# The norm guard as a third tuple of the aggregate, and all sums of the third attention ahead of the last value products

### What does this kernel compute?

```python
def _layernorm(x, axis=-1, eps=1e-05):
    m = jnp.mean(x, axis=axis, keepdims=True)
    v = jnp.var(x, axis=axis, keepdims=True)
    return (x - m) / jnp.sqrt(v + eps)

x = x + L0_xattn(_layernorm(x), ctx); x = x + L0_ffn(_layernorm(x))   # experts, top 2 of 8
x = x + L1_xattn(_layernorm(x), ctx); x = x + L1_ffn(_layernorm(x))   # experts, top 2 of 8
x = x + L2_xattn(_layernorm(x), ctx); x = x + L2_ffn(_layernorm(x))   # 8-bit quantised
x = x + L3_xattn(_layernorm(x), ctx); x = x + L3_ffn(_layernorm(x))   # linear attention; experts
# L2_xattn: 16 heads of 8, causal:
scores = where(causal, q @ k.T * 8 ** -0.5, -inf); attn = softmax(scores); out = (attn @ v) @ Wo.T
# L3_xattn has two norms more inside, over 512 columns, with the same eps
```

### Which lines change?

The statistics tile `bn` gets room for a third tuple (count, mean, M2) in three variants. GpSimd fills it once at the start: count 0, mean 0, M2 = D times eps (for n = 1 another eps, for the 512-wide norm INNER times eps). `bn_aggr` then reads 9 numbers instead of 6, and the variance that it writes already holds eps. The instruction that added eps is gone for n = 0 to 5, 7 and for the output norm; GpSimd's power reads the variance directly. For n = 1 the second, differently shifted value stays one instruction. Four small GpSimd instructions are new at the start, and VectorE waits for them before the first norm. In the third attention `values(r)` is split into `sums(r)` and `products(r)`, and the order on TensorE is changed.

```diff
-        bn = sb("bn", [T, 6])
+        EPS_TUPLES = [EPS, EPS ** 2 / (1.0 + EPS)]
+        bn = sb("bn", [T, 3, 9])
...
-                nc.gpsimd.tensor_tensor(rstd[:, n:n + 1], veps[:, n:n + 1], neghalf[:], ALU.pow).then_inc(rstd_ready, 1)
+                nc.gpsimd.tensor_tensor(rstd[:, n:n + 1], mv[:, n, 1:2], neghalf[:], ALU.pow).then_inc(rstd_ready, 1)
...
+                shifted = mv3[:, 1, 1:2] if k else ve3[:, 0:1]
+                nc.gpsimd.tensor_tensor(rs3[:, k:k + 1], shifted, neghalf[:], ALU.pow).then_inc(rs3_ready, 1)
...
+            nc.gpsimd.memset(bn[:, :, 6:9], 0.0).then_inc(shifts_made, 1)
+            pool.wait_ge(shifts_made, 1)
+            for k, m2 in enumerate((D * EPS_TUPLES[0], D * EPS_TUPLES[1], INNER * EPS_TUPLES[0])):
+                nc.gpsimd.memset(bn[:, k, 8:9], m2).then_inc(shifts_made, 1)
...
-                link(nc.vector.bn_stats(bn[:], src))
-                link(nc.vector.bn_aggr(mv[:, n], bn[:]))
+                stats = bn[:, 1] if n == 1 else bn[:, 0]
+                link(nc.vector.bn_stats(stats[:, 0:6], src))
+                shifted = nc.vector.bn_aggr(mv[:, n], stats)
...
+                shifted.then_inc(veps_ready, 1)
+                dve.wait_ge(veps_ready, n + 1 if n < 6 else n)
                 if n == 5:
                     nc.vector.tensor_scalar(xn[:, n], src, mv[:, n, 0:1], None, ALU.subtract).then_inc(xn_ready, 1)
-                    nc.vector.tensor_scalar(veps[:, n:n + 1], mv[:, n, 1:2], EPS, None, ALU.add).then_inc(veps_ready, 1)
                     return
-                shift = EPS ** 2 / (1.0 + EPS) if n == 1 else EPS
-                nc.vector.tensor_scalar(veps[:, n:n + 1], mv[:, n, 1:2], shift, None, ALU.add).then_inc(veps_ready, 1)
...
-                link(nc.vector.bn_stats(bn3[:, 1], o3))
-                link(nc.vector.bn_aggr(mv3[:, 1], bn3[:, 1]))
-                nc.vector.tensor_scalar(ve3[:, 1:2], mv3[:, 1, 1:2], EPS, None, ALU.add).then_inc(ve3_ready, 1)
+                link(nc.vector.bn_stats(bn[:, 2, 0:6], o3))
+                nc.vector.bn_aggr(mv3[:, 1], bn[:, 2]).then_inc(ve3_ready, 1)
+                dve.wait_ge(ve3_ready, 2)
...
+            dve.wait_ge(shifts_made, 4)
             attention(0)
...
                     less_maxima(1)
                     less_maxima(2)
-                    values(0)
+                    sums(0)
                     less_maxima(3)
-                    values(1)
-                    values(2)
-                    values(3)
+                    sums(1)
+                    products(0)
+                    sums(2)
+                    products(1)
+                    sums(3)
+                    products(2)
+                    products(3)
```

More of the change, by code:

```diff
@@ L123, in build @@
         log_gain = sb("log_gain", [128, 1])
-        bn = sb("bn", [T, 6])
+        EPS_TUPLES = [EPS, EPS ** 2 / (1.0 + EPS)]
+        bn = sb("bn", [T, 3, 9])
         mv = sb("mv", [T, 8, 2])
-        veps = sb("veps", [T, 9])
+        veps = sb("veps", [T, 1])
         rstd = sb("rstd", [T, 9])
@@ L234, in build @@
         lno = half_diff[:]
-        bn3 = sb("bn3", [T, 2, 6])
         mv3 = sb("mv3", [T, 2, 2])
@@ L252, in build @@
         dchain, pchain = sem("dchain"), sem("pchain")
+        shifts_made = sem("shifts_made")
         x_ready, mv_ready, xn_ready, xnT_ps, xnT_ready = [sem(n) for n in (
@@ L396, in deviation @@
                 pool.wait_ge(veps_ready, n + 1 if n < 6 else n)
-                nc.gpsimd.tensor_tensor(rstd[:, n:n + 1], veps[:, n:n + 1], neghalf[:], ALU.pow).then_inc(rstd_ready, 1)
+                nc.gpsimd.tensor_tensor(rstd[:, n:n + 1], mv[:, n, 1:2], neghalf[:], ALU.pow).then_inc(rstd_ready, 1)
             def deviation3(k):
                 pool.wait_ge(ve3_ready, k + 1)
-                nc.gpsimd.tensor_tensor(rs3[:, k:k + 1], ve3[:, k:k + 1], neghalf[:], ALU.pow).then_inc(rs3_ready, 1)
+                shifted = mv3[:, 1, 1:2] if k else ve3[:, 0:1]
+                nc.gpsimd.tensor_tensor(rs3[:, k:k + 1], shifted, neghalf[:], ALU.pow).then_inc(rs3_ready, 1)
             nc.gpsimd.memset(ones[:], 1.0).then_inc(ones_made, 1)
@@ L470, in _ @@
             pool.wait_ge(x_ready, 1)
-            link(nc.gpsimd.tensor_tensor(rstd[:, 8:9], veps[:, 8:9], neghalf[:], ALU.pow))
+            link(nc.gpsimd.tensor_tensor(rstd[:, 8:9], veps[:], neghalf[:], ALU.pow))
             link(nc.gpsimd.tensor_scalar(xres[:, 0], x[:], mv[:, 1, 0:1], rstd[:, 8:9], ALU.subtract, ALU.mult))
@@ L758, in layer_norm @@
                 src = out_of(n // 2) if n in (1, 3, 5) else x[:]
-                link(nc.vector.bn_stats(bn[:], src))
-                link(nc.vector.bn_aggr(mv[:, n], bn[:]))
+                stats = bn[:, 1] if n == 1 else bn[:, 0]
+                link(nc.vector.bn_stats(stats[:, 0:6], src))
+                shifted = nc.vector.bn_aggr(mv[:, n], stats)
                 if n == 6:
+                    link(shifted)
                     nc.vector.tensor_scalar(xn[:, n], x[:], mv[:, n, 0:1], None, ALU.subtract).then_inc(xn_ready, 1)
-                    link(nc.vector.tensor_scalar(ve3[:, 2:3], mv[:, n, 1:2], EPS, EPS, ALU.add, ALU.mult))
+                    link(nc.vector.tensor_scalar(ve3[:, 2:3], mv[:, n, 1:2], EPS, None, ALU.mult))
                     return
+                shifted.then_inc(veps_ready, 1)
+                dve.wait_ge(veps_ready, n + 1 if n < 6 else n)
                 if n == 5:
                     nc.vector.tensor_scalar(xn[:, n], src, mv[:, n, 0:1], None, ALU.subtract).then_inc(xn_ready, 1)
-                    nc.vector.tensor_scalar(veps[:, n:n + 1], mv[:, n, 1:2], EPS, None, ALU.add).then_inc(veps_ready, 1)
                     return
-                shift = EPS ** 2 / (1.0 + EPS) if n == 1 else EPS
-                nc.vector.tensor_scalar(veps[:, n:n + 1], mv[:, n, 1:2], shift, None, ALU.add).then_inc(veps_ready, 1)
                 if n == 1:
-                    nc.vector.tensor_scalar(veps[:, 8:9], mv[:, 1, 1:2], EPS, None, ALU.add).then_inc(mv_ready, 1)
+                    nc.vector.tensor_scalar(veps[:], mv[:, 1, 1:2], EPS_TUPLES[0] - EPS_TUPLES[1], None, ALU.add).then_inc(mv_ready, 1)
                     residual(0)
@@ L1321, in less_maxima, with onto, sums @@
                     last.then_inc(st_ps, 1)
-                def values(r):
+                def onto(dst, r, s, left):
+                    tile, h = slice(TILE * s, TILE * (s + 1)), HG * r + s
+                    return mm(dst[tile], left, Ex[:, T * h:T * (h + 1)], start=r == 0, stop=True, skip_group_check=True)
+                def sums(r):
                     if r == 0:
@@ L1328, in values @@
                         pe.wait_ge(exp_ready, g + r + 1)
-                    def onto(dst, s, left, first):
-                        tile, h = slice(TILE * s, TILE * (s + 1)), HG * r + s
-                        return mm(dst[tile], left, Ex[:, T * h:T * (h + 1)], start=first, stop=True, skip_group_check=True)
                     for s in range(HG):
@@ L1336, in values, with products @@
                             pe.wait_ge(head_exp_ready, s + 1)
-                        last = onto(sums_at(K), s, Oz[:, TILE * r:TILE * (r + 1)], r == 0)
+                        last = onto(sums_at(K), r, s, Oz[:, TILE * r:TILE * (r + 1)])
                     if r == GR - 1:
                         last.then_inc(sums_done, 1)
+                def products(r):
                     for s in range(HG):
-                        last = onto(values_at(K), s, Vz[:, TILE * (HG * r + s):TILE * (HG * r + s + 1)], r == 0)
+                        last = onto(values_at(K), r, s, Vz[:, TILE * (HG * r + s):TILE * (HG * r + s + 1)])
                     if r == GR - 1:
                         last.then_inc(av_done, 1)
+                def values(r):
+                    sums(r)
+                    products(r)
                 if K < 2:
```

### Where does the old version spend its time?

How to read it: one execution, slowest core, us unless ns; L and a number is a source line. 1 busy time by engine, 2 the same in 40 slices (tenths; PEclk the granted TensorE clock), 3 DMA queues, 4 the chain that set the end, 5 groups by cost and what they waited for, 6 DMA issues and landing times.

```text
span 119.8 us, 2795 instructions; the slowest of 8 cores (118.6 to 119.8 us)
## 1 busy us (share of the span) xinstructions
PE 109.4 (91%) x1049; PEld 96.2 (80%) x1049; DVE 71.2 (59%) x254; ACT 62.9 (53%) x184; POOL 27.1 (23%) x54
## 2 busy tenths in 40 slices
PE   6979997999999999996999989979889898999992
PEld 6958885999987799784799957667879686999991
DVE  1358377534658788565389984977763865322151
ACT  4024813575438899892177276742800652575640
POOL 5139926283003000200860006201001012000000
PEclk9999999999999999999999999999999999999999
DMA  1789999999999999820000000000000000000000
GB/s 41 122 225 190 257 247 306 323 369 314 257 335 327 319 316 327 354 96 0 0 0 5 3 0 3 5 0 0 0 0 5 0 0 0 0 5 3 0 0 25
DMA packets 4048, 14.31 MB, mean 119 GB/s; under 512 B 577, under 2 KB 1730, under 8 KB 3394
## 3 DMA queue, kind: packets, MB, share of 16 engines
q1 hardware_dynamic: 4034, 14.13, 38.5%
HBM read 14.06 MB, written 0.07 MB: 118 GB/s over the span
## 4 chain that ended last, share of the span: by engine, by line
PE 63%; DVE 17%; ACT 7%; issue 4%; DMA 4%; POOL 1%; SPq 1%; POOLq 0%; DVEq 0%
PE bank L1545 16%; PE bank L1564 12%; PE bank L1332 5%; ACT hs L558 5%; PE bank L1457 5%; PE bank L1471 4%; DMA params<-params_in 4%; PE bank L1295 2%; DVE rinv L876 2%; DVE negmb L867 2%; PE bank L1319 1%; ACT early L624 1%; PE bank L1439 1%; PE bank L1250 1%; POOL rs L401 1%
## 5 line engine op out<-in xcount | busy, mean ns | idle before, releaser
L1545 PE MATMUL bank<-xnT,moe 128*128 128x128 f32 x160 | 21.8, 278 | 0.3 <-DVE xnT L786 0.3
L1457 PE MATMUL bank<-ones 128*128 128x128 f32 x132 | 19.8, 296 | 1.1 <-POOL ones L403 1.1
L1545 PEld LDWEIGHTS bank<-xnT,moe 128*128 128x128 f32 x160 | 19.5, 192 | 0.7 <-DVE xnT L786 0.7
L1457 PEld LDWEIGHTS bank<-ones 128*128 128x128 f32 x132 | 18.4, 213 | 1.1 <-POOL ones L403 1.1
L659 ACT ACTIVATE hs<-bank,moe 128x128 f32<-128x128 f32 x48 | 13.9, 368 | 8.3 <-PE bank L1545 8.3
L1564 PE MATMUL bank<-moe,hs 128*128 128x128 f32 x120 | 16.6, 278 | 0.0
L1564 PEld LDWEIGHTS bank<-moe,hs 128*128 128x128 f32 x120 | 14.8, 192 | 0.4
L397 POOL TENSOR_TENSOR rstd<-veps,neghalf 128x1 f32<-128x1 f32 x7 | 3.9, 557 | 38.4 <-DVE veps L772 32.6
L1019 DVE SCALAR_TENSOR_TENSOR acc<-bank,wgt,acc 128x128 f32<-128x128 f32 x16 | 5.6, 349 | 10.2 <-PE bank L1564 10.1
L512 ACT ACTIVATE early<-bank 128x384 f32<-128x384 f32 (+2 forms) x10 | 4.8, 480 | 5.2 <-PE bank L1713 1.7
L1471 PE MATMUL bank<-early 128*128 128x128 f32 x48 | 6.6, 281 | 0.0
(11 more groups left out here) (328 smaller groups left out, 217.9 us busy)
## 6 DMA issues: line engine op xcount, KB each, us to landing
moe<-moe_in SPq DMA_DIRECT2D x4, 1028.0 KB, 16.6
moe<-moe_in SPq DMA_DIRECT2D x4, 768.0 KB, 18.4
moe<-moe_in SPq DMA_DIRECT2D x4, 514.0 KB, 12.4
params<-params_in SPq DMA_DIRECT2D x1, 1100.0 KB, 11.6
params<-params_in SPq DMA_DIRECT2D x1, 802.0 KB, 8.4
params<-params_in SPq DMA_DIRECT2D x1, 768.0 KB, 10.4
params<-params_in SPq DMA_DIRECT2D x1, 455.0 KB, 5.5
early<-gens_in SPq DMA_DIRECT2D x1, 384.0 KB, 5.1
```

Source lines behind the costliest of these rows:

```text
L1457: mm(bank[ps][:, 0:128], ones[:], ones[:], start=True, stop=True)
L1545: last = mm(dst, expert(m, e)[:, cols], xnT[:, n], start=True, stop=True)
```

### How long did it take before?

| what | before |
|---|---|
| time, median of 3 runs | 121.45 us |
| span of the profiled execution, slowest of 8 cores | 119.8 us (cores: 118.6 to 119.8) |
| PE busy (share of span) | 109.4 us (91%) |
| DVE, ACT, POOL busy | 71.2, 62.9, 27.1 us |
| granted TensorE clock, all 40 slices | 9 tenths or more |
| chain that ended last, by engine | PE 63%, DVE 17%, ACT 7%, issue 4%, DMA 4%, POOL 1% |

### What happened to the run time?

Run time stayed within half a per cent, down by 0.32%.

| | kernel before | changed kernel |
|---|---|---|
| median time of 8 runs each, side by side | 121.41 us (121.20 to 121.53) | 121.04 us (120.88 to 121.28) |
| ratio to before, 95% interval | | 0.9968 (0.9958 to 0.9979) |
| span of the profiled execution, slowest core | 119.8 us | 119.3 us |
| DVE instructions, busy | 254, 71.2 us | 246, 70.4 us |
| POOL instructions, busy | 54, 27.1 us | 58, 27.7 us |

What follows compares the result with a forecast made beforehand. It took the short chain from one part's output through the norm to the next part's first product as the bound; gains of 0.50 us less about 0.05 for longer aggregates gave 0.45 us, so 121.0 us, range 120.7 to 121.4.

Steps and rivals of the forecast that it cites:

- Norms 3, 1 and 4: 0.08, 0.07 and 0.07 us: Norm 3's deviations gain 0.08 us, its first transpose standing behind fillers; at norms 1 and 4 VectorE's next instruction moves up 0.07 each.
- Norm 7: 0.17 us: Power starts about 0.2 us earlier with the deviations' transpose waiting for it; centring gains 0.07; with the rows' copy, 0.17 counted.
- Output norm: 0.09 us: Power comes 0.2 us earlier, but the output product runs to 98.92 and the power ended at 98.97, so 0.09 counts.
- The order of sums: at most 0.05, I count 0.02 us: Third attention: last sums finish one block of products earlier, but VectorE rounds weights until 78.50; at most 0.05 us, 0.02 counted.
- Norm 2 has slack: Norms 0 and 2 were said to have slack, so no gain was counted there.
- Norm 5 gains nothing: At norm 5 the eps instruction ran beside the centring and behind it, so removing it gains nothing.
- about 0.05 us for longer aggregates: Deduction of about 0.05 us from the summed gains, for aggregates of 9 numbers instead of 6.
- the fills at the start have slack: The four small fills at the kernel's start were said to have slack, so no cost was counted.
- The forecast's way to the slower side: Each aggregate 0.09 us longer on seven norms, 0.63 against 0.50 saved, giving 121.7 us; slower by over 0.2% had chance 0.08.

### Why was the prediction right, and where it was not?

The forecast was 121.0 us, in a range of 120.7 to 121.4, and faster. Measured were 121.04 us against 121.41 before, ratio 0.9968. The sum, 0.45 us, is nearly what the traces show between norm 1's statistics and the end (99.45 to 98.99 us). But that is luck: norm 7 was put 0.10 us too high and the output norm 0.09, the order of sums 0.11 too low and norm 2 0.05, and these misses cancelled.

**The main cause.** The third tuple takes one 0.15 us VectorE instruction out of each norm, between the aggregate and the centring of the rows, and 0.07 us of it stood in the chain. With the tuple alone the kernel took 0.9970 of the time before, 0.32 us less in the trace. With the tuple in place but VectorE's instruction kept, its result unread, 0.27 us of the changed kernel's gain was lost (ratio 0.9984). The rest is the order of sums in the third attention: with all its sums ahead of the last value products, and the eps instructions as before, the kernel gained 0.14 us (ratio 0.9986).

**"Norms 3, 1 and 4: 0.08, 0.07 and 0.07 us."** Measured 0.09, 0.10 and 0.05. Near, but for the stated reason only at norm 4: one issue slot less the 0.014 us by which the aggregate grew.

Norm 3's reason was wrong. The forecast put its gain on the deviations alone, as the first transpose stood behind fillers. That transpose starts 0.05 to 0.06 us behind the end of the centring in both kernels (57.34 to 57.40 before, 57.19 to 57.24 after), so it waited for the centring. With VectorE's instruction kept and the power early, 0.06 of the 0.09 us was lost and 0.03 stayed, so both branches count.

At norm 1 the forecast named only VectorE's own slot. Before, VectorE started its normalising instruction 0.035 us behind the power's end on all cores (19.32 to 19.35), so the power came last. In the changed kernel it starts 0.11 us behind the power (19.18 to 19.29) and 0.08 us before the printed end of VectorE's instruction in front, so VectorE's own queue holds it. The earlier power and the slot each have a share: with the slot kept, 0.04 of the 0.10 us stayed.

**"Norm 7: 0.17 us."** Measured 0.07. The power did start 0.18 us earlier, but the last multiply needs both the turned deviations and ScalarE's copy of the turned, centred rows. Before, that copy ended at 101.42 and the multiply started at 101.57 on the deviations; in the changed kernel it starts at 101.12, 0.10 us behind the copy's end at 101.02. The forecast knew of this branch and did not work it out: with the same 0.10 us it could have started at 101.52, 0.05 us below the old start. To that it added little, though the centring began 0.06 us sooner after the statistics (0.56 for 0.62): the centring itself took 0.31 us instead of 0.28, and the transpose behind it came only 0.03 us sooner (0.92 for 0.95).

**"Output norm: 0.09 us."** Measured 0.003 us (2.623 to 2.620). The forecast was right that the power ended last, and wrong on what that was worth. It compared printed ends, 98.92 of the product and 98.97 of the power, which are 0.05 us apart and not 0.09, and left the handovers out. VectorE followed the power by 0.09 us and, where the product alone decides, follows the product by 0.14: 98.97 + 0.09 and 98.92 + 0.14 are both 99.06. With the instruction put back there, so that the power came 0.18 us later than in the changed kernel, the stage took 2.625 us. The Trainium skill, "Perfetto Trace Analysis", section "Per-engine timelines", says that TensorE's end time is computed from the size of the instruction and that the write's acknowledgement and the semaphore come after it; the 0.14 us here agree.

**"The order of sums: at most 0.05, I count 0.02 us."** Measured 0.13, the largest miss. The step that failed was to read the end of VectorE's roundings, 78.50, as the earliest start of the reciprocal. VectorE starts its next instruction 0.08 to 0.09 us before the printed end of the one in front (in the changed kernel the roundings end at 78.25 and the reciprocal starts at 78.16), so it could have started at 78.41. It waited for the last sums, which ended at 78.48, and started 0.07 us behind them. Two runs show it: in the old order, with one weight's roundings moved behind the attention, VectorE stood idle for 0.72 us and the stage stayed at 5.42 us; in the new order the same move brought it from 5.29 to 5.20. So the sums ended last before the change, VectorE's roundings after it, and these keep 0.09 us of the 0.22 that the new order offers. On the overlap the Trainium skill, "Perfetto Trace Analysis", section "Optimizing Scalar/DVE Operations", says of the data-access overhead in a VectorE instruction's profiled latency that its write-acknowledgement half overlaps with the next instruction; the trace shows such an overlap, 0.08 to 0.09 us at these 128 x 512 instructions.

**"Norm 2 has slack."** It had little: the stretch around it gained 0.05 us. TensorE was busy with keys and values, and its first transpose is printed 0.96 us behind the norm's statistics in both kernels. But the weight load of that transpose waited for the centred rows: it starts 0.05 to 0.06 us behind the centring's end (37.70 to 37.76; after the change 37.59 to 37.64), and VectorE's copy of the result starts 0.42 us behind that end in both (38.12 and 38.01). Norm 0 stands in the stretch where the cores differ by 1 us, so its slack can't be read.

**"Norm 5 gains nothing", "about 0.05 us for longer aggregates", "the fills at the start have slack".** These held. Norm 5's stage is 0.01 us longer; the aggregate takes 0.014 us more, 0.07 us over the five norms of the chain that gained, which the measured stages hold already; GpSimd's four fills are over at about 1.7 us, and norm 0's statistics start at 2.79 us on the slowest core of both kernels. The forecast's way to the slower side, an aggregate half as long again (0.09 us each), is off by a factor of six.

### What carries over to other kernels?

- A small instruction between a statistic and the two instructions that read it delays both. Price each branch up to where they meet, with its own handovers, before a gain is written down: at norm 7 one branch moved by 0.18 us and the meeting point by 0.07.
- Two printed ends close ahead of a start don't tell what removing one of them is worth. Add to each the handover seen where it alone decides: 0.09 us behind the power and 0.14 behind the product turned ends 0.05 us apart into a tie. The real releaser's gap is also the steadier one from core to core. Then put the cost back in one place and see whether the stage moves.
- When the reader of a result is moved forward, ask what stands in front of it on its own engine. In the third attention the cap on the new order was 0.09 us of rounding on VectorE, and moving it behind the reciprocal only held the next norm.

### What did the runs show of the hardware?

- `bn_aggr` of nine numbers takes 194 to 198 ns, of six 181 to 183 ns: 14 ns for a third tuple, where the eps instruction took 153 to 154 ns and held the next one by 0.07 us.
- The centring of norms 2, 4 and 7 takes 275 to 278 ns behind the eps instruction and 285 to 314 ns straight behind the aggregate, on every core; with the unread eps instruction kept it is 276 to 278 again, although GpSimd's power ran beside it there too (from 100.35, the centring from 100.37). So part of the slot is paid back by a longer first instruction. What makes it longer was not tried.
- Dependent engines hand over at different cost, from printed end to start: TensorE to VectorE 0.14 us at the output norm, 0.07 at the reciprocal (78.48 to 78.55) and 0.04 at the turned deviations (57.86 + 0.29 to 58.19); GpSimd's power to VectorE 0.09 us at the output norm and 0.035 at norm 1; ScalarE's copy to VectorE 0.10 us; VectorE's aggregate to GpSimd's power, without the eps instruction, 0.07 us (97.76 to 97.83).
- From norm 1 on, eight cores that run the same program agree within 0.02 us in every short stage of every run. A stage of 2 to 5 us in one trace separates kernels that the whole time, with its interval of 0.1%, can't. Ahead of norm 1 the same cores differ by 1 us; the cause was not traced.
